# Forty matrix products without a reader in TensorE's order, around the end of the retention stage

## The chip, the cores and the metric

The kernel runs on one core of a Trainium2 chip. The metric is the device time of one launch in microseconds (us); lower is better. TensorE (PE in the profile) multiplies matrices into PSUM, VectorE (DVE) and ScalarE (ACT) read PSUM and compute, GpSimd (POOL) computes on SBUF alone, and SyncE (SP) issues most transfers.

## The reference, cut to what matters

Four blocks follow one another on x of 2 x 1024 x 128, each with its layer norm:

```python
x = L0_attn_x                                             # (2, 1024, 128)
x = _layernorm(x + _L0_attn_ref(x, Wq, Wk, Wv, Wg, Wo, gn_weight, gn_bias))   # retention, 8 heads, gated
x = _layernorm(x + _L0_ffn_ref(x, ...))                   # causal attention of 16 heads of 8, then 4 experts
x = _layernorm(x + _L1_attn_ref(x, ...))                  # full attention, 16 heads of 8
x = _layernorm(x + _L1_ffn_ref(x, weight))                # product with a ternary weight
```

The change lies where the first block ends and the second begins. Retention's last steps for one tile of 128 rows are: normalise the output per head, scale and shift it, multiply it by silu of the gate, multiply by Wo, add x. The second block's attention is a softmax:

```python
scores = jnp.einsum('bhqd,bhkd->bhqk', q, k) / np.sqrt(HEAD_DIM)
scores = jnp.where(causal, scores, -jnp.inf)
attn = jax.nn.softmax(scores, axis=-1)
out = jnp.einsum('bhqk,bhkd->bhqd', attn, v)
```

## The kernel before, in words

**Retention** goes over 16 tiles (0 to 15) of 128 rows in a software pipeline. Its last steps for tiles 14 and 15 are not in that loop. They are entries of the next stage's order, named D16a (the gate's product of tile 15, `gate_product`, L485), D16b (`project_out` of tile 14, the product with Wo, L495), D16c (`turn_normed` of tile 15, transposes, L504), D17a (`project_out` of tile 15) and D17b (VectorE alone: x is added and normalised, and the bank of the attention's sums is cleared). `project_out` of a tile waits for VectorE's product of the scaled output and the gate (`gated`, L542).

**The attention stage** treats 16 heads in groups of four, for queries in halves of 512 columns; one such piece is a "block pair" m, and it has 4 or 8 tiles of keys. A unit (m, j) is one such tile. The scores are computed twice. First come the maxima (entry A, two halves x = 0 and 1 for each unit): two products (L1413), where the unit lies on the diagonal four more with the mask (L1420), and a VectorE maximum over both banks (L1829). When a block pair's maxima are done, M transposes them (L1461), ScalarE copies them (L1732), GpSimd splits them into three bf16 parts (L1293 to L1296) and sends them by three transfers (L1303) into the queries' rows. Then come the scores that are used (entry S, L1481 and L1489; ScalarE's exponential L1667 follows) and the product with the values (entry V, L1515). The maxima run 8 units ahead of the scores at the start.

**The order** is one list made by `order()`, and each engine walks through it and takes the entries that concern it. It is a loop over steps s from -9: in each step and for each half x there is S of unit s (from s = 0), half of the step's maxima, and V of unit s - 1 (from s = 1); after both halves come the entries that `after` has for the step. Steps -8 to -1 have one unit of maxima each, units 0 to 7. `batch1_projections` gives retention's last entries their steps, and with them the first projections of the second block (hn, T0 L1427, Q L1434, lat L1442). TensorE executes strictly in this order. The maxima's products and many other entries share a ring of two pairs of PSUM banks (2 and 3, 0 and 1): each entry waits until the entry two before it has been read. S writes banks 4 to 6, V bank 7.

`identb` is a 128 x 128 bf16 plane of the constant `masks`, which holds 12 such planes.

Of the kernel before, what the change touches and what calls it, by code (L numbers as in the profile page):

```python
# [191 lines left out]
def build(nc, d, out, phases=5):  # L192
    ctx = ExitStack()
    with ctx:
# [7 lines left out]
        def bank(b):  # L202
            return PS[:, b, :]
# [14 lines left out]
        masks = A.tile(12, P, dtype=BF16)  # L218
        identb = masks[:, 9, :]
# [60 lines left out]
        lat, latT = [A.tile(QT, KV) for _ in range(2)], [A.tile(C, rows=KV) for _ in range(2)]  # L280
# [28 lines left out]
        hn = A.tile(NT, P + 1)  # L309
# [11 lines left out]
        rank, over, need, start = A.tile(NT, NE), A.tile(NE, NT), A.tile(NE), A.tile(NE)  # L321
# [88 lines left out]
        def ready(e, s, n):  # L410

            if n >= 1:
                e.wait_ge(s, n)
# [75 lines left out]
        def project_out(pe, i):  # L489

            pe.wait_ge(u_ready, i + 1)
            ready(pe, y_added, i)
            ready(pe, use_emptied, sum(at <= (i + 2, 1) for at in USES))
            for s in range(RH):
                ins = nc.tensor.matmul(bank(7)[:, 0:P], uu[:, s, :], wo[:, s, :],  # L495
                                       start=(s == 0), stop=(s == RH - 1))
            ins.then_inc(y_done, 1)
# [490 lines left out]
        def tiles(m):  # L988

            return QT if m < BLOCKS and m % 2 == 0 else NT  # L990

        def first_unit(m):
            return sum(tiles(k) for k in range(m))
# [15 lines left out]
        def scanned(u):  # L1009


            if u < AHEAD:
                return u - AHEAD
            if u < 2 * LEADS[0] - AHEAD:
                return (u - AHEAD) // 2
            if u < CROSS:
                return u - LEADS[0]
            if u < CROSS + NT:
                return CROSS - 7 + (u - CROSS) // 2
            return max(u - LEADS[1], CROSS - 7 + NT // 2)  # L1020
# [22 lines left out]

        def batch1_projections():

            at = [(-9, e) for e in (("D16a", 15), ("D16b", 15), ("hn", 2), ("T0", 2), ("D16c", 15), ("Q", 2), ("lat", 2),
                                    ("ls", 2), ("q_rot", 2))]
            at += [(-7, ("D17a", 15)), (-6, ("D17b", 15)), (-2, ("ln3", 3)),
# [3 lines left out]
            for m in (2, 3):  # L1052
                at += [(7 * m - 6 + 2 * d, ("q" + kind, m)) for d, kind in enumerate(("_part0", "_rem", "_part1", "_part2"))]
                at += [(10 * m - 10 + d, ("k" + kind, m)) for d, kind in enumerate(("_part0", "_rem", "_part1", "_part2"))]
            return at

        def order():

            after, scans = {}, {}
            for u in range(NU):
                scans.setdefault(scanned(u), []).append(u)
            for m in range(MS):
                end = first_unit(m + 1)
                after.setdefault(scanned(end - 1) + 1, []).extend([("M", m), ("split", m)])
                after.setdefault(end + 1 + O_LAG, []).append(("O", m))
                if m // 2 % NG == NG - 1:
                    bc = (m // 2 // NG, m % 2)  # L1070
                    after.setdefault(end + 1 + N_LAG, []).append(("N", bc))
                    after.setdefault(end + 1 + Y_LAG, []).append(("Y", bc))
            for step, e in batch1_projections():
                after.setdefault(step, []).append(e)
            for b in range(B):
                for step, e in experts_of(b):
                    after.setdefault(step, []).append(e)

            for step, e in ((-10, ("L", 0)), (-10, ("L", 1)), (-9, ("W", 0)), (-8, ("T", 0)), (-7, ("T", 1)),
                            (-6, ("P", 0)), (-5, ("P", 1)), (-4, ("R", 0)), (-3, ("R", 1)),  # L1080
                            (0, ("L", 2)), (2, ("Ta", 2)), (3, ("P", 2)), (4, ("R", 2))):
                after.setdefault(NU + step, []).append(e)
            assert max(map(len, scans.values())) <= HG // 2
            seq = []
            for s in range(min(after), NU + Y_LAG + 2):
                pairs = [("A", (u, x)) for u in scans.get(s, []) for x in range(2)]
                for x in range(2):
                    if 0 <= s < NU:
                        seq.append(("S", (s, x)))
                    seq += pairs[x * len(pairs) // 2:(x + 1) * len(pairs) // 2]  # L1090
                    if 0 < s <= NU:
                        seq.append(("V", (s - 1, x)))
                seq += sorted(after.get(s, []), key=lambda e: (e[0] != "put") + (e[0] == "split"))
            return seq + [("L", 3), ("Ta", 3), ("P", 3), ("R", 3)]
# [27 lines left out]
        def attention():  # L1122
# [246 lines left out]
            def _(pe):  # L1369
# [4 lines left out]
                for kind, k in order():  # L1374
# [11 lines left out]
                        gate_product(pe, k)  # L1386
                    elif kind == "D16b":
                        project_out(pe, k - 1)
                    elif kind == "D16c":
                        turn_normed(pe, k)  # L1390
                    elif kind == "D17a":
                        project_out(pe, k)
                    elif kind == "A":

                        u, x = k
                        m, j = us[u]
# [41 lines left out]
                    elif kind == "lat":  # L1438

                        taken(pe, "T0", k)  # L1440
                        for t in range(4):
                            ins = nc.tensor.matmul(bk[:, t * KV:(t + 1) * KV], hT[k % 2][:, t * P:(t + 1) * P], wdkv,  # L1442
                                                   start=True, stop=True)
# [7 lines left out]
                    elif kind == "V0":  # L1451

                        taken(pe, "KL", k)
                        for t in range(4):
                            ins = nc.tensor.matmul(bk[:, t * P:(t + 1) * P], latT[k % 2][:, t * P:(t + 1) * P], wuv,
                                                   start=True, stop=True)
# [5 lines left out]
                    elif kind == "S":  # L1462

                        s, x = k
                        m, kt = us[s]
# [7 lines left out]
                        q = HG * s + 2 * x  # L1473
# [19 lines left out]
                    elif kind == "V":  # L1493

                        u, x = k
                        m, kt = us[u]
# [17 lines left out]
                        for h in range(HG if o < end else 0):  # L1514
                            ins = nc.tensor.matmul(PS[h * VROWS:h * VROWS + VW, AV_BANK, o:end], V[:, b, kt, HG * g + h, :],  # L1515
                                                   Pr[u % PROBS][:, h, o:end],
                                                   start=(kt == 0 and x == 0), stop=(kt == tiles(m) - 1), skip_group_check=True)
# [14 lines left out]
                    elif kind == "Y":  # L1532
# [4 lines left out]
                        for t in range(QT):  # L1537
                            ins = nc.tensor.matmul(bk[:, t * P:(t + 1) * P], OT[:, c * C + t * P:c * C + (t + 1) * P],
                                                   wout, start=True, stop=True)
# [8 lines left out]
                    elif kind == "G":  # L1548
# [4 lines left out]
                        for t in range(NT):  # L1553
                            ins = nc.tensor.matmul(bk[:, t * NE:(t + 1) * NE], h2T[:, t * P:(t + 1) * P],
                                                   gate, start=True, stop=True)
                        ins.then_inc(ring_full, 1)
                    elif kind == "C":
# [5 lines left out]
                                         start=True, stop=False)  # L1563
                        for t in range(NT):
# [3 lines left out]
                                                   start=False, stop=t == NT - 1)  # L1568
# [24 lines left out]
                    elif kind == "y":  # L1593
# [3 lines left out]
                        for z in range(EM):  # L1597
                            ins = nc.tensor.matmul(bk[:, 0:P], hid[i % 2][:, z * P:(z + 1) * P],  # L1598
                                                   w2.rearrange("p m o -> p (m o)")[:, bass.ds(steer[b][i] + z * P, P)],
                                                   start=z == 0, stop=z == EM - 1)  # L1600
# [29 lines left out]
                    elif kind == "P":  # L1630
                        pe.wait_ge(t_quant, 1)
                        taken(pe, "T" if k < B else "Ta", k)
                        for t in range(QT):
                            ins = nc.tensor.matmul(bk[:, t * P:(t + 1) * P], t_xT[:, QT * k + t, :], tw,
                                                   start=True, stop=True)
# [431 lines left out]
```

## Time and profile before

| | us |
|---|---|
| median of 3 runs | 1054.89 |
| the runs | 1052.58, 1054.89, 1054.91 |
| the profiled execution | 1053.03 |
| its span | 1050.9 |

| engine | busy us | share of the span |
|---|---|---|
| PE | 903.7 | 86% |
| DVE | 775.0 | 74% |
| ACT | 662.1 | 63% |
| POOL | 381.6 | 36% |

TensorE's mean granted clock over the span was 0.949 of full speed. The profile also has the span in 40 slices, of 26.3 us each, the chain of work that ended last, and the instructions in order of time. A timeline line has the start, the time from start to end, engine, line, operation, output and input, the count, and in brackets how long the engine was idle before it and what ended that. A line marked `x16` stands for 16 instructions in a row.

### The profile page before, as it was taken

The page shows a single profiled execution, that of the slowest core. Times are in us where ns is not written, and L with a number is a line of the kernel's source. Part 1 is how long each engine was busy: PE and PEld are TensorE (multiplying, and loading weights), DVE is VectorE, ACT ScalarE, POOL GpSimd, SP SyncE. Part 2 cuts the span into 40 slices and gives each one's busy share as a digit, 9 for nine tenths or more (in the row PEclk, how much of TensorE's full clock was granted, in tenths as well). Part 3 has the DMA queues.
Part 4 walks back from the last instruction along what each step waited for, and adds up shares of the span by engine and source line. Part 5 has one row for each costly group of instructions (what it writes and reads, how often), then busy time and mean ns, then how long its engine had stood idle before and what let it go on. Part 6 is the DMA issues. An engine that isn't in the chain of part 4 may idle for free.

```text
span 1050.9 us, 22801 instructions
## 1 busy us (share of the span) xinstructions
PE 903.7 (86%) x9022; PEld 453.0 (43%) x9022; DVE 775.0 (74%) x1247; ACT 662.1 (63%) x1349; POOL 381.6 (36%) x577
## 2 busy tenths in 40 slices
PE   5999999998578789988798878889988999999872
PEld 3778777878323333344373322226422222222232
DVE  3667676775575668777458588796889999999855
ACT  2555565565236567765446656775767988988961
POOL 2754767766343431223444302242332112112110
PEclk8999999999867899999799999999999999999995
DMA  8000000200400043111320421022206000100000
GB/s 286 1 2 1 1 1 2 71 1 8 138 19 22 20 159 99 38 38 37 97 89 25 152 61 37 5 89 86 70 1 194 20 19 20 37 2 3 4 22 20
DMA packets 49341, 52.50 MB, mean 50 GB/s; under 512 B 8811, under 2 KB 40555, under 8 KB 49077
## 3 DMA queue, kind: packets, MB, share of 16 engines
q1 hardware_dynamic: 44948, 48.12, 14.9%
q0 software_dynamic: 4288, 2.94, 1.1%
q8 instruction: 72, 1.18, 0.5%
q14 instruction: 33, 0.26, 0.1%
HBM read 32.37 MB, written 19.68 MB: 50 GB/s over the span
## 4 chain that ended last, share of the span: by engine, by line
PE 50%; DVE 28%; ACT 8%; issue 7%; POOL 4%; DMA 2%; SPq 1%; DVEq 0%; ACTq 0%; POOLq 0%
DVE arena L1829 20%; PE banks L1515 10%; PE banks L1481 7%; PE banks L1413 4%; ACT arena L1667 4%; PE banks L740 3%; PE banks L485 3%; PE banks L495 2%; PE banks L1590 2%; PE banks L1598 2%; PE banks L673 2%; PE banks L735 1%; PE banks L699 1%; ACT arena L521 1%; PE banks L723 1%
## 5 line engine op out<-in xcount | busy, mean ns | idle before, releaser
L1829 DVE TENSOR_REDUCE arena<-banks 128x2 f32<-128x1024 f32 (+1 forms) x448 | 474.7, 1105 | 95.7 <-PE banks L1420 57.2
L1667 ACT ACTIVATE arena<-banks 128x512 f32<-128x512 f32 (+3 forms) x896 | 444.7, 550 | 145.2 <-PE banks L1481 80.2
L1515 PE MATMUL banks<-arena 128*9 128x256 f32 (+1 forms) x3328 | 259.5, 385 | 8.7 <-ACT arena L1680 6.2
L1481 PE MATMUL banks<-arena 61*128 61x512 bf16 (+4 forms) x896 | 170.9, 374 | 35.5 <-ACT arena L1667 29.1
L1413 PE MATMUL banks<-arena 56*128 56x512 bf16 (+3 forms) x896 | 168.8, 371 | 29.4 <-DVE arena L1829 26.2
L1293 POOL CAST arena<-arena 16x128 bf16<-16x128 f32 x32 | 9.0, 281 | 347.5 <-ACT arena L1732 343.6
L1481 PEld LDWEIGHTS banks<-arena 61*128 61x128 bf16 (+1 forms) x896 | 44.9, 93 | 202.1 <-ACT arena L1667 172.7
L1515 PEld LDWEIGHTS banks<-arena 128*9 128x9 f32 x3328 | 50.3, 89 | 137.0 <-issue 85.2
L1413 PEld LDWEIGHTS banks<-arena 56*128 56x128 bf16 x896 | 45.4, 96 | 54.3 <-DVE arena L1829 48.4
L1303 POOL DMA_DIRECT2D arena<-arena x96 | 55.2, 579 | 10.7 <-POOL arena L1296 9.2
L521 ACT ACTIVATE arena<-banks,arena 128x128 f32<-128x128 f32 x128 | 46.4, 478 | 0.5 <-PE banks L504 0.5
L1420 PE MATMUL banks<-arena 64*128 64x128 bf16 x576 | 46.2, 230 | 0.0
L383 POOL TENSOR_TENSOR arena<-arena 128x8 f32<-128x8 f32 (+1 forms) x29 | 45.1, 1557 | 2.4
L1333 POOL DMA_INDIRECT expert_rows<-arena x22 | 21.4, 973 | 56.9 <-DVE arena L1925 56.9
L511 ACT ACTIVATE arena<-banks 128x1024 f32<-128x1024 f32 x16 | 16.4, 1023 | 39.9 <-PE banks L740 39.9
L554 DVE TENSOR_TENSOR arena<-banks,arena 128x128 f32<-128x128 f32 x16 | 4.7, 291 | 47.0 <-PE banks L495 47.0
L1489 PE MATMUL banks<-arena 64*128 64x128 bf16 x512 | 38.4, 223 | 0.0
L529 ACT ACTIVATE arena<-banks 128x1024 f32<-128x1024 f32 x16 | 16.4, 1026 | 33.9 <-PE banks L485 32.5
L495 PE MATMUL banks<-arena 128*128 128x128 f32 x256 | 32.8, 283 | 5.0 <-DVE arena L542 5.0
L767 DVE TENSOR_TENSOR arena<-banks,arena 128x1024 f32<-128x1024 f32 x16 | 19.5, 1221 | 23.8 <-PE banks L673 23.7
L485 PE MATMUL banks<-arena 128*128 128x128 f32 x256 | 33.8, 287 | 2.6 <-DVE arena L770 2.6
L1420 PEld LDWEIGHTS banks<-arena 64*128 64x128 bf16 x576 | 29.6, 102 | 13.0 <-issue 2.5
(234 smaller groups left out, 1390.5 us busy)
## 6 DMA issues: line engine op xcount, KB each, us to landing
arena<-k_products SPq DMA_DIRECT2D x32, 224.0 KB
arena<-q_products SPq DMA_DIRECT2D x64, 112.0 KB
q_products<-arena SPq DMA_DIRECT2D x16, 384.0 KB, 3.4
k_products<-arena SPq DMA_DIRECT2D x16, 384.0 KB, 3.7
arena<-e_w SPq DMA_DIRECT2D x22, 256.0 KB, 3.3
arena<-arena POOLq DMA_DIRECT2D x96, 4.0 KB, 1.7
sorted_rows<-c_pads SPq DMA_DIRECT2D x2, 709.5 KB, 8.1
arena<-sorted_rows SPq DMA_DIRECT2D x2, 709.5 KB, 4.8
```

The source lines that it names most:

```text
L383: link(eng.tensor_tensor(y, v, epst[:, 1:2].to_broadcast(list(v.shape)), ALU.pow))
L485: ins = nc.tensor.matmul(bank(s // 4)[:, (s % 4) * P:(s % 4 + 1) * P], wg[:, s * P:(s + 1) * P], XT[:, i, :], start=True, stop=True)
L495: ins = nc.tensor.matmul(bank(7)[:, 0:P], uu[:, s, :], wo[:, s, :], start=(s == 0), stop=(s == RH - 1))
L521: ins = nc.scalar.activation(ga[:, s, :], bank(4 + s // 4)[:, (s % 4) * P:(s % 4 + 1) * P], ACT.Identity, scale=gn[:, 0, s:s + 1], bias=gn ...
L1303: g_.dma_start(rows, nmp[k % 2][:, i, :]).then_inc(mrow[k % 2], 16)
L1413: ins = nc.tensor.matmul(bank(first + par)[:, 0:hi - lo], Qs[k_][rows, qc, x, qo:qo + P], Ks[k_][rows, x, lo:hi], start=True, stop=not (di ...
L1420: ins = nc.tensor.matmul(bank(first + par)[:, o:o + P], masks[rows, one, :], masks[rows, two, :], start=False, stop=z == len(terms) - 1)
L1481: ins = nc.tensor.matmul(bank(S_BANK + (q + par) % SCORES)[:, o:C], Ks[n % NS][rows, x, kt * P:(kt + 1) * P], Qs[n % NS][rows, c, x, o:C], ...
L1489: ins = nc.tensor.matmul(bank(S_BANK + (q + par) % SCORES)[:, o:o + P], masks[rows, 2 + z, :], masks[rows, z, :], start=False, stop=z == 1)
L1515: ins = nc.tensor.matmul(PS[h * VROWS:h * VROWS + VW, AV_BANK, o:end], V[:, b, kt, HG * g + h, :], Pr[u % PROBS][:, h, o:end], start=(kt = ...
L1667: s_.activation(Pr[s % PROBS][:, h, o:C], bank(S_BANK + q % SCORES)[:, o:C], ACT.Exp) \
L1829: v_.tensor_reduce(of, two_banks, AX.X, ALU.max).then_inc(ring_dve, 1)
```

## The change

Entries `warm` are put into the order, which only TensorE takes. An entry `("warm", k)` issues k products of the bf16 plane `identb` (128 x 128) with 512 columns of `masks`, into bank 6. They wait for no semaphore and raise none, and nothing reads what they write. There are 8 between D16a and D16b, 2 behind the first unit's maxima (step -8), 6 before D17a (step -7), and 2 behind each half of the maxima of steps -6 to -1 (12 x 2 = 24): 40 products in all.

```diff
         def batch1_projections():
-            at = [(-9, e) for e in (("D16a", 15), ("D16b", 15), ("hn", 2), ("T0", 2), ("D16c", 15), ("Q", 2), ("lat", 2),
+            at = [(-9, e) for e in (("D16a", 15), ("warm", 8), ("D16b", 15), ("hn", 2), ("T0", 2), ("D16c", 15), ("Q", 2), ("lat", 2),
                                     ("ls", 2), ("q_rot", 2))]
-            at += [(-7, ("D17a", 15)), (-6, ("D17b", 15)), (-2, ("ln3", 3)),
+            at += [(-8, ("warm", 2)), (-7, ("warm", 6)), (-7, ("D17a", 15)), (-6, ("D17b", 15)), (-2, ("ln3", 3)),
...
                     if 0 <= s < NU:
                         seq.append(("S", (s, x)))
                     seq += pairs[x * len(pairs) // 2:(x + 1) * len(pairs) // 2]
+                    if -6 <= s < 0:
+                        seq.append(("warm", 2))
                     if 0 < s <= NU:
                         seq.append(("V", (s - 1, x)))
...
                     elif kind == "D16b":
                         project_out(pe, k - 1)
+                    elif kind == "warm":
+
+                        for _ in range(k):
+                            nc.tensor.matmul(bank(6), identb, masks[:, 4:8, :].rearrange("p m q -> p (m q)"),
+                                             start=True, stop=True)
```

## Rows read from the trace of the kernel before

**Rows 1.** The page's slices, TensorE's granted clock in tenths, 40 slices of the span.

```profile
PEclk8999999999867899999799999999999999999995
```

**Rows 2.** Windows; columns: stretch, PE, PEld, DVE, ACT, POOL busy (count), clock, DMA share, GB/s.

```profile
272.00:274.00 2.00, 0.37 (x12) 0.37 (x12) 0.98 (x8) 2.00 (x8) 0.68 (x2) 1.00 0.99 229
274.00:276.00 2.00, 1.19 (x18) 0.65 (x12) 1.61 (x4) 0.82 (x3) 1.67 (x6) 0.56 0.93 206
...
280.00:282.00 2.00, 2.00 (x21) 1.75 (x20) 0.04 (x1) 0.00 (x0) 0.52 (x1) 0.74 0.00 0
...
286.00:288.00 2.00, 0.78 (x4) 0.19 (x4) 1.97 (x4) 0.00 (x0) 0.00 (x0) 0.97 0.00 0
...
304.00:306.00 2.00, 1.67 (x26) 0.53 (x22) 2.00 (x2) 0.47 (x2) 0.00 (x0) 0.76 0.00 0
...
314.00:316.00 2.00, 0.77 (x6) 0.41 (x8) 0.73 (x1) 0.91 (x2) 0.00 (x0) 0.80 0.00 0
```

**Rows 3.** Timeline, 260 to 282 us: retention's drain, all engines.

```profile
260.39 1.95 PE L485 MATMUL banks<-arena 128*128 128x128 f32 x16
...
264.81 2.05 PE L495 MATMUL banks<-arena 128*128 128x128 f32 x16 [2.47 <-DVE arena L542]
...
273.63 0.23 PE L1413 MATMUL banks<-arena 56*128 56x128 bf16 x2 [2.17 <-DMA arena<-q_products]
...
274.50 0.40 PE L1413 MATMUL banks<-arena 56*128 56x256 bf16 x2 [0.35 <-DVE arena L1829]
...
275.11 0.42 PE L1420 MATMUL banks<-arena 64*128 64x128 bf16 x4
...
276.35 1.68 DVE L542 TENSOR_TENSOR arena<-arena 128x1024 f32<-128x1024 f32 x1
...
278.08 3.46 PE L495 MATMUL banks<-arena 128*128 128x128 f32 x16 [2.55 <-DVE arena L542]
```

**Rows 4.** Timeline, 282 to 295 us: the lead of maxima.

```profile
282.98 0.39 PE L1413 MATMUL banks<-arena 56*128 56x512 bf16 x2 [0.78 <-DVE arena L1829]
...
283.20 0.28 PE L1420 MATMUL banks<-arena 64*128 64x128 bf16 x4
...
287.52 2.35 DVE L1829 TENSOR_REDUCE arena<-banks 128x2 f32<-128x1024 f32 x2
...
289.92 0.29 PE L1413 MATMUL banks<-arena 56*128 56x128 bf16 x2 [0.75 <-DVE arena L1829]
...
290.47 0.76 DVE L1829 TENSOR_REDUCE arena<-banks 128x2 f32<-128x256 f32 x2 [0.60 <-PE banks L1420]
...
291.45 1.95 POOL L1303 DMA_DIRECT2D arena<-arena  x3 [0.31 <-POOL arena L1296]
291.60 3.76 DVE L1829 TENSOR_REDUCE arena<-banks 128x2 f32<-128x1024 f32 x4 [0.38 <-PE banks L1413]
...
294.01 0.40 PE L1413 MATMUL banks<-arena 56*128 56x256 bf16 x2 [0.52 <-DVE arena L1829]
```

**Rows 5.** Timeline, 294 to 315 us: the first units of scores.

```profile
294.66 0.61 PE L1481 MATMUL banks<-arena 59*128 59x512 bf16 x2
...
295.56 1.28 ACT L1667 ACT_TABLE_LOAD   x1 [6.08 <-PE banks L1489]
...
298.90 4.08 DVE L1829 TENSOR_REDUCE arena<-banks 128x2 f32<-128x768 f32 x4 [0.59 <-PE banks L1420]
...
302.80 0.64 PE L1413 MATMUL banks<-arena 56*128 56x512 bf16 x2
...
303.22 0.42 PE L1420 MATMUL banks<-arena 64*128 64x128 bf16 x4
...
303.69 2.36 DVE L1829 TENSOR_REDUCE arena<-banks 128x2 f32<-128x1024 f32 x2 [0.70 <-PE banks L1420]
...
314.63 0.39 PE L1481 MATMUL banks<-arena 59*128 59x512 bf16 x2 [2.48 <-issue]
```

**Rows 6.** A window of one microsecond in a later stretch of scores and values.

```profile
598.00:599.00 1.00, 0.62 (x8) 0.15 (x8) 0.00 (x0) 1.00 (x4) 0.50 (x2) 0.75 0.99 339
```

## The prediction

> **What bounds the kernel now.** Read the slices first: TensorE's granted clock is full nearly everywhere, and its longest low part is slices 11 to 14, from 263 to 368 us [rows 1]. Windows over that part give the edges. A window of 2 us at 0.56 was at half speed (1.2 instead of 2.4 GHz) for 0.88/0.5 = 1.76 us of its 2, so the clock fell at 274.2; by the same sum it rose at 281.0, fell at 287.9, rose at 305.0 and fell again at 315.2 [rows 2]. The change touches the first two low stretches, 6.8 and 17.1 us long, and stands between 262 and 294 us.
>
> Then read the timeline for what TensorE waits for. In the drain it stands 2.47 us ahead of D16b, 2.17 us for the first stack of queries, and 2.55 us ahead of D17a for VectorE's L542 [rows 3]. In the lead of maxima VectorE is the bound: its maxima take 2.35/2 = 1.18 us for each half of a unit, and TensorE's two products 0.39 [rows 4]. VectorE stands idle only around the narrow unit 5 (0.60 and 0.38 us), and in the first units of scores for 0.59 and 0.70 us behind products at half clock [rows 4, 5]. So the length of this part is: D16b, D17a and the stack's transfer, then VectorE, then TensorE and VectorE by turns.
>
> **What one added product costs.** No row has a bf16 product of 128 rows by 512 columns. A pair of 512-column products on the two halves of the array starts at 282.98, and the next thing streams at 283.20: 0.22 us at full clock [rows 4]. The same pair at half clock takes 302.80 to 303.22, 0.42 us [rows 5]. An added product streams as many columns through the whole array, so I take 0.22 and 0.42. Bounds: 0.39/2 = 0.20 below (the time of a pair shared out), 0.39 above at full clock [rows 4], 0.64 at half clock [rows 5]. All 40 at 0.22 are 8.8 us of TensorE; what matters is what they push.
>
> **The eight before D16b.** D16a ends at 260.39 + 1.95 = 262.34, D16b starts at 264.81 when L542 is done [rows 3]. Eight times 0.22 is 1.8 us in a gap of 2.47: nothing, with the clock full at 274 and no low slice ahead of it [rows 1, 2]. At 0.39 each they would take 3.1 and cost 0.65 us. They add no cover for the 2.17 us before the first maxima, which stays.
>
> **The two behind unit 0.** Unit 0 ends its streaming near 274.1, and unit 1 starts at 274.50 on VectorE's release [rows 3]. Two take 0.44 at full clock, so 0 to 0.1 us late; at half clock 0.84, so 0.4 us late. Unit 1's maxima stand ahead of L542 on VectorE, and L542 ahead of D17a, so what is lost here is on the path.
>
> **The six before D17a.** Unit 1 ends at 275.11 + 0.42 = 275.53, D17a starts at 278.08 [rows 3]. Six take 1.3 us at full and 2.5 at half clock; the gap is 2.55. Nothing in both cases. This is where I see the gain: D17a is the same sixteen products as D16b, 3.46 us at half clock against 2.05 at full [rows 3]. Either the clock does not fall at 274.2, or it falls and TensorE is then busy nearly without a break from 273.6 on, where before it was idle for 2.55 of 3.8 us; before, it took D17a itself (278.08 to 281.0) to bring the clock back. So D17a runs at 2.05 in both: **-1.4 us**. VectorE is behind it at once, with unit 2's maxima, so all of it moves the path.
>
> **The 24 in the lead.** At full clock half a unit is 0.22 (512 columns) to 0.45 us of streaming (0.22 and its mask products) plus 0.44, under VectorE's 1.18. The wide units 3, 4 and 6 cost nothing. Unit 5 has 128 columns and maxima of 0.38 us, and there TensorE decides: from its start at 289.92 to the maxima of unit 6 at 291.60 it was 1.68 us [rows 4]. Now: 0.17 (streaming, from unit 0's pace in rows 3) + 0.44 + 0.17 + 0.44 + 0.39 = 1.6 us. No change, the faster clock pays for the four products. In front of the first S the half unit of 256 columns and two products take 0.65 us, where the half unit alone took 294.66 - 294.01 = 0.65 at half clock [rows 4, 5]. No change again. If the transfers of the maxima rows (L1303) [rows 4] are what S really waits for, they move by the same 1.4 us, since M does.
>
> **The first units of scores.** They have no added products and only inherit the clock. S to the table load was 295.56 - 294.66 = 0.90 us [rows 5]; at full clock the same products take about 0.5. The next S and unit 9's products reach VectorE 0.4 us earlier against its 0.59 us of idle time, and 0.6 of its 0.70 us of idle at 303.69 goes, since the half unit ahead of it (from 302.80, mask products from 303.22) and the products before that shrink to half [rows 5]. At most 1.4 us together, if the clock holds from 288 to 305; none if it falls at 294. That it can fall there is seen at 598.5, in a stretch of scores with TensorE busy 0.62 [rows 6]. I take **-1.0 us**.
>
> What is late next: S of block pair 1 at 314.63, which waits 2.48 us for its own transfers [rows 5]. Their chain starts at maxima inside this part and moves along. The stretch of half clock from 315.2 follows from that wait and stays.
>
> Sum: -1.4 + 0.1 - 0.1 - 1.0 = **-2.4 us**, against 1053.03 (a span of 1050.9 and 2.1 around it), which gives 1050.6. The profiled execution is one of the fast ones: the four times shown are 1052.58, 1053.03, 1054.89 and 1054.91, with a mean of 1053.85. The low stretches lie differently in each execution, I suppose, and one more or less at half clock is what 2 us would be. I therefore set the sum against the mean: **1051.5 us**, 0.2% below it and 0.3% below the median shown.
>
> The Trainium skill speaks against a gain as fixed as this ("TensorE: Matmul & The Clock Gate", Part 1: The HAM clock gate): the monitor is not aligned with a kernel's start, so one and the same kernel goes cold and warm at different places from execution to execution. The spread of the four times agrees with that, but no run so far shows the clocks of two of them. By that rule the sum would be -1 in some executions and -4 or -5 in others, as in the rivals B and C.
>
> **Rivals.**
> B, the clock is held in the drain alone (20%): it falls again in the lead or at the first S. For it: the fall at 598.5 [rows 6]. Against it: the added products nearly double TensorE's work in the lead. Then -1.4 and a few tenths back for unit 5: -1.1, 1052.7.
> C, a low stretch beyond is missed too (13%): moved by 2.4 us, the wait before 314.63 lets the clock fall for a shorter time or not at all. In the 6.8 us from 315.2 the chain is mostly products at half clock, of which full clock would take back 2 us or so: -4.5, 1049.4. The same size results if some executions of before fall in the gap of 2.47 us ahead of D16b, which the eight products fill. Against it: nothing in that wait is changed.
> D, nothing arrives (13%): what is won is lost at a later change of the clock, or the clock does not answer to these products, which have no reader but stream like others: 1053.9.
> E, slower (9%): the clock stays at half in the lead. Then half a unit is up to 0.64 + 0.84 = 1.48 us against VectorE's 1.18, and narrow ones 0.32 + 0.84 against 0.38. Summed over the twelve halves: 5.6 us of streaming and 24 x 0.42 = 10.1 make 15.7 us where 13.1 passed (from D17a's end at 281.54 to 294.66), and with unit 1 late by 0.4: +2.9, 1056.8. It decides from the point where the clock is low at 281. Against it: D17a alone brought it back there before.
>
> **How the numbers follow.** My forecast has 45%, with its own range from 1050.0 to 1053.0. The range for 8 in 10 reaches over B and D and the nearer part of C: 1048.9 to 1054.6. No change is within 0.3%, 3.2 us, about what a measurement of this kernel can tell. My forecast lies near that edge: faster gets C and somewhat over half of the forecast's own part (0.42), slower most of E (0.08), the rest 0.50.
>
> **What would show it.** The clock in the window 278 to 280 should read 1.00 and D17a about 2.05 us; if D17a takes 3.4, the main term is wrong. The eight must end before L542 does. The clock should be full from 281 to 294, and the distance between maxima of wide units 1.18 us; if it is 1.4 or more, E holds. The time from the first S to S of block pair 1 was 20.0 us (294.66 to 314.63) and should be 19; if it is 20, B holds. Unit 5 to unit 6 should be 1.6 us. If these are met and the time is not 2 us lower, later changes of the clock decide (D), and a prediction from one execution's stretches was too narrow.

## The result and the profile after

The changed kernel takes 1048.34 us at the median of 11 executions (1044.99 to 1052.80) against 1053.11 us for the kernel before on the same chips (11 executions, 1050.27 to 1054.91). The ratio is 0.9959, with an interval from 0.9941 to 0.9978: 4.3 us faster. Two more timings of the same kernel gave 0.9968 (0.9950 to 0.9986) and 0.9958 (0.9940 to 0.9976). Over all of them its mean is 1048.3 us (34 executions, standard error 0.4; one disturbed execution of 1061 us is left out) and that of before 1052.1 us (112 executions, 0.2), so 3.8 us. The forecast was a gain of 2.4 us, to 1051.5 us, and 1048.34 lies below the range of 1048.9 to 1054.6.

The profiled execution of the changed kernel is the slowest of its 11, at 1052.80 us with a span of 1049.9, only 1.0 us under the span of before. What it shows is the place of the change. First the drain, in its timeline:

```profile
260.70 1.95 PE L485 MATMUL banks<-arena 128*128 128x128 f32 x16
...
262.70 1.67 PE L1394 MATMUL banks<-arena 128*128 128x512 bf16 x7
...
265.11 2.05 PE L495 MATMUL banks<-arena 128*128 128x128 f32 x16 [0.74 <-DVE arena L542]
...
275.16 2.74 PE L1394 MATMUL banks<-arena 128*128 128x512 bf16 x6
...
276.24 2.09 DVE L542 TENSOR_TENSOR arena<-arena 128x1024 f32<-128x1024 f32 x1
...
278.38 2.08 PE L495 MATMUL banks<-arena 128*128 128x128 f32 x16 [0.48 <-DVE arena L542]
```

L1394 are the added products (one of the first eight has no record in the trace). All lines behind the change have moved down by 7 in the source: L1413 of before is L1420 here, L1829 is L1836. TensorE still waits for L542 in both places, for 0.74 and 0.48 us where it was 2.47 and 2.55, so nothing is late for them: D16b starts 4.4 us and D17a 17.7 us behind D16a in both kernels. D17a takes 2.08 us where it took 3.46 [rows 3].

Then the lead of maxima and the way to the first S:

```profile
288.91 0.23 PE L1420 MATMUL banks<-arena 56*128 56x128 bf16 x2 [0.85 <-DVE arena L1836]
...
289.18 0.60 PE L1394 MATMUL banks<-arena 128*128 128x512 bf16 x2
...
289.72 0.23 PE L1420 MATMUL banks<-arena 56*128 56x128 bf16 x2
...
290.97 3.55 DVE L1836 TENSOR_REDUCE arena<-banks 128x2 f32<-128x1024 f32 x4 [0.43 <-PE banks L1420]
...
293.38 0.28 PE L1420 MATMUL banks<-arena 56*128 56x256 bf16 x2 [0.19 <-DVE arena L1836]
...
293.71 0.60 PE L1394 MATMUL banks<-arena 128*128 128x512 bf16 x2
...
294.25 0.39 PE L1488 MATMUL banks<-arena 59*128 59x512 bf16 x2
...
302.42 2.36 DVE L1836 TENSOR_REDUCE arena<-banks 128x2 f32<-128x1024 f32 x2 [0.70 <-PE banks L1427]
...
313.79 0.61 PE L1488 MATMUL banks<-arena 59*128 59x512 bf16 x2 [2.55 <-issue]
```

Two added products hold TensorE from 289.18 to 289.72, 0.27 us each. From unit 5 to unit 6's maxima it is 290.97 - 288.91 = 2.06 us, where before had 1.68 [rows 4], and from unit 7's second half to the first S 0.87 us, where before had 0.65 [rows 4, 5]. VectorE's idle time of 0.70 us ahead of the maxima at 302.42 is still there [rows 5].

The windows of both kernels show where the clock was low. The columns are the stretch, the busy time of PE, PEld, DVE, ACT and POOL with counts, the granted clock, the DMA share and GB/s. Before:

```profile
284.00:294.00 10.00, 3.97 (x33) 1.43 (x29) 8.76 (x13) 0.27 (x1) 3.75 (x9) 0.69 0.01 1
294.00:304.00 10.00, 8.53 (x70) 3.54 (x70) 8.00 (x9) 5.20 (x9) 4.11 (x13) 0.50 0.01 2
```

The changed kernel:

```profile
284.00:294.00 10.00, 7.13 (x50) 2.15 (x49) 8.70 (x12) 0.27 (x1) 4.78 (x10) 1.00 0.01 1
294.00:304.00 10.00, 7.60 (x76) 2.72 (x76) 8.55 (x9) 5.20 (x9) 3.06 (x11) 0.75 0.01 2
```

The lead is at full clock, as the page's slices of the changed kernel also say (the eleventh and twelfth read 9 and 8, where they were 8 and 6 [rows 1]):

```profile
PEclk8999999999987899999799999999999999999995
```

Half of the stretch behind the first S is at half clock again: a granted clock of 0.75 over 10 us. All five profiles of the changed kernel have such a fall, at 297 to 299 us.

### The profile page after: what moved, and what is told of

The parts are those of the page before. It is cut to its first block, busy times and chain, and to the rows that moved or that the text cites. A ratio compares the mean times of both kernels' runs of the same rounds, so it can differ in the third digit from the quotient of the medians.

```text
span 1049.9 us, 22877 instructions
## 1 busy us (share of the span) xinstructions
PE 912.9 (87%) x9058; PEld 454.7 (43%) x9062; DVE 775.8 (74%) x1247; ACT 662.0 (63%) x1349; POOL 380.4 (36%) x577
## 4 chain that ended last, share of the span: by engine, by line
PE 50%; DVE 27%; ACT 8%; issue 7%; POOL 3%; DMA 3%; SPq 2%; DVEq 0%; ACTq 0%; POOLq 0%
DVE arena L1836 19%; PE banks L1522 10%; PE banks L1488 7%; PE banks L1420 4%; ACT arena L1674 4%; PE banks L740 3%; PE banks L485 3%; PE banks L495 2%; PE banks L1597 2%; PE banks L1605 2%; PE banks L673 2%; PE banks L735 1%; PE banks L699 1%; ACT arena L521 1%; PE banks L723 1%
## 5 line engine op out<-in xcount | busy, mean ns | idle before, releaser
L1836 DVE TENSOR_REDUCE arena<-banks 128x2 f32<-128x1024 f32 (+1 forms) x448 | 475.1, 1106 | 93.0 <-PE banks L1427 56.0
L1488 PE MATMUL banks<-arena 61*128 61x512 bf16 (+4 forms) x896 | 170.8, 374 | 33.4 <-ACT arena L1674 28.6
L1420 PE MATMUL banks<-arena 56*128 56x512 bf16 (+3 forms) x896 | 168.1, 369 | 26.6 <-DVE arena L1836 23.4
L1420 PEld LDWEIGHTS banks<-arena 56*128 56x128 bf16 x896 | 45.1, 96 | 54.1 <-DVE arena L1836 47.3
L529 ACT ACTIVATE arena<-banks 128x1024 f32<-128x1024 f32 x16 | 16.4, 1025 | 34.0 <-PE banks L485 32.6
L767 DVE TENSOR_TENSOR arena<-banks,arena 128x1024 f32<-128x1024 f32 x16 | 19.6, 1222 | 24.2 <-PE banks L673 24.1
L485 PE MATMUL banks<-arena 128*128 128x128 f32 x256 | 34.2, 289 | 2.7 <-DVE arena L770 2.7
L673 PE MATMUL banks<-arena 128*128 128x512 f32 x64 | 33.1, 642 | 2.0 <-DMA arena<-c_gk 2.0
```

Of the source, the lines that this page charges most:

```text
L485: ins = nc.tensor.matmul(bank(s // 4)[:, (s % 4) * P:(s % 4 + 1) * P], wg[:, s * P:(s + 1) * P], XT[:, i, :], start=True, stop=True)
L673: ins = nc.tensor.matmul(bank(c), XT[:, n + 1, :], wqk[:, c * 512:(c + 1) * 512], start=True, stop=True)
L1420: ins = nc.tensor.matmul(bank(first + par)[:, 0:hi - lo], Qs[k_][rows, qc, x, qo:qo + P], Ks[k_][rows, x, lo:hi], start=True, stop=not (di ...
L1488: ins = nc.tensor.matmul(bank(S_BANK + (q + par) % SCORES)[:, o:C], Ks[n % NS][rows, x, kt * P:(kt + 1) * P], Qs[n % NS][rows, c, x, o:C], ...
L1836: v_.tensor_reduce(of, two_banks, AX.X, ALU.max).then_inc(ring_dve, 1)
```

## The experiments

I read three landmarks in each profile, the start of D16a, the first S and the first S of the second block pair, and beside them the distance between the third and the fourth M (there are 32, one for each block pair). "Place" is D16a to the first S plus from there to the S of the second block pair. "Low us" is the mean time at half clock per execution, 2 x (1 - granted clock) x span over the executions timed in that run. The kernels b_look1 and b_look2 are before once more, e_all, e_all2, a_look1 and a_look2 the changed kernel once more; the four with "look" have one execution each.

| kernel | D16a to S | S to S | place | third to fourth M | span | median us | low us |
|---|---|---|---|---|---|---|---|
| before | 34.3 | 20.0 | 54.2 | 32.6 | 1050.9 | | 114 |
| b_look1 | 34.8 | 19.6 | 54.4 | 32.4 | 1052.6 | | |
| b_look2 | 34.3 | 19.7 | 54.1 | 32.8 | 1049.5 | | |
| changed | 33.6 | 19.5 | 53.1 | 32.8 | 1049.9 | 1048.3 | 92 |
| e_all | 33.5 | 19.5 | 53.1 | 28.7 | 1048.1 | 1047.5 | 95 |
| e_all2 | 33.5 | 19.4 | 52.9 | 28.8 | 1044.9 | 1048.1 | 94 |
| a_look1 | 33.5 | 19.5 | 53.0 | 29.0 | 1043.3 | | |
| a_look2 | 33.5 | 19.4 | 52.9 | 29.0 | 1046.7 | | |
| e_eight | 34.9 | 19.6 | 54.5 | 32.3 | 1052.8 | 1052.9 | 109 |
| e_drain | 32.9 | 19.6 | 52.5 | 29.0 | 1047.1 | 1052.0 | 105 |
| e_lead | 34.9 | 18.0 | 52.9 | 28.9 | 1045.6 | 1051.5 | 104 |
| e_narrow | 34.5 | 19.2 | 53.7 | 28.6 | 1045.8 | 1053.7 | 114 |
| e_trim | 32.8 | 19.8 | 52.6 | 32.9 | 1047.0 | 1051.7 | 104 |
| e_fill | 33.5 | 19.3 | 52.8 | 28.5 | 1041.5 | 1045.6 | 79 |
| e_fill2 | 33.5 | 19.5 | 53.0 | 28.5 | 1042.5 | 1045.7 | 80 |
| e_filltrim | 32.8 | 19.3 | 52.1 | 28.5 | 1042.8 | 1045.9 | 82 |
| b_fill | 34.1 | 18.9 | 53.0 | 28.5 | 1043.8 | 1046.3 | 99 |
| b_fill9 | 34.9 | 20.0 | 54.9 | 29.4 | 1048.9 | 1051.8 | 111 |
| e_fillall | 35.1 | 18.3 | 53.4 | 28.5 | 1040.4 | 1043.0 | 70 |
| e_fillall2 | 33.6 | 19.4 | 52.9 | 28.5 | 1040.3 | 1042.8 | 65 |

**The parts alone.** The eight:

```diff
-at += [(-8, ("warm", 2)), (-7, ("warm", 6)), (-7, ("D17a", 15)), ...
+at += [(-7, ("D17a", 15)), ...
-                    if -6 <= s < 0:
-                        seq.append(("warm", 2))
```

> Only the eight products ahead of D16b. Theory A (the gain is the clock of the drain's end, the lead and the first units): the clock was full at D16b in the profiled execution, so nothing, -0.5 to +0.5 us. Rival B (many executions of before lose the clock in the gap of 2.47 us ahead of D16b and the profiled one was not among them): about -2 us, half of the whole gain of some 4.5 us. If all of the gain is something else than the clock, nothing can be said of this part.

Measured: ratio 0.9992 (0.9972 to 1.0013), low clock 109 us. D17a is at half clock in its profile. The gain of 0.8 us lies nearer to theory A than to the rival, but the interval reaches to -2.9 us, so this run alone does not rule out the 2 us of the rival. That the clock can fall in that gap at all is shown further down by b_look2.

The two and the six:

```diff
-(("D16a", 15), ("warm", 8), ("D16b", 15), ...
+(("D16a", 15), ("D16b", 15), ...
-                    if -6 <= s < 0:
-                        seq.append(("warm", 2))
```

> Only the two behind unit 0 and the six before D17a. Theory A: D17a at full clock, 2.05 to 2.1 us instead of 3.46, and the clock falls again in the lead: -1.4 us and no more. Rival B: the same or less, -1. A third theory C, that being at full clock at D17a shifts where the clock falls later on: between -1.4 and -4 us.

Measured: ratio 0.9987 (0.9959 to 1.0014). D17a takes 2.05 us, and D16a to the first S is 1.4 us shorter than in the profiled before, which is the whole of D17a. The clock then falls in the lead at 285 us. The interval, -4.3 to +1.5 us, holds -1.4 and zero alike, and theory C as well.

The 24 in the lead:

```diff
-(("D16a", 15), ("warm", 8), ("D16b", 15), ...
+(("D16a", 15), ("D16b", 15), ...
-at += [(-8, ("warm", 2)), (-7, ("warm", 6)), (-7, ("D17a", 15)), ...
+at += [(-7, ("D17a", 15)), ...
```

> Only the 24 in the lead of maxima. Theory A: D17a stays at half clock in most executions (3.46 us), the lead costs 0.65 us at unit 5 and before the first S as in the profile of the changed kernel, and the first units of scores gain up to 1.4 us from the clock: -0.8 us by itself. Rival D (the lead is what gives the rest of the gain, because a clock that is full at the first S also stays full over the next wait for rows at 315 us in many executions): -2.5 to -3.5 us.

Measured: ratio 0.9999 (0.9973 to 1.0026). Its profile separates price and gain. D16a to the first S is 0.65 us longer than before, which is what the 24 cost; the profiles of before differ among themselves by 0.6 us here, but the timeline of the changed kernel has the same cost at unit 5 (0.4 us) and ahead of the first S (0.2 us). In that execution the clock then stayed full from 281 to 311 us, and the way to the S of the second block pair is 2.0 us shorter, more than the 1.4 us that the forecast had as its most. The time over the whole does not settle between the theory and the rival: the interval is -2.8 to +2.7 us. The window behind the first S, which comes at 295.15 us there:

```profile
294.00:304.00 10.00, 6.79 (x91) 2.91 (x92) 9.26 (x11) 5.20 (x9) 3.86 (x13) 1.00 0.01 2
```

**Is it the clock?** The forty with 32 columns in place of 512:

```diff
-nc.tensor.matmul(bank(6), identb, masks[:, 4:8, :].rearrange("p m q -> p (m q)"),
+nc.tensor.matmul(bank(6)[:, 0:32], identb, masks[:, 4, 0:32],
```

> All forty products at their places, but with 32 columns instead of 512. Theory A: a product of 32 columns is no work for the clock; D17a is at half clock again and the time is that of before, 0 to +0.5 us. If the gain is not the clock but the instructions' presence or the order (rival E), the gain of some 4.5 us stays.

Measured: ratio 1.0011 (0.9985 to 1.0036), low clock 114 us, that of before. So forty instructions at these places do nothing by themselves, where with 512 columns the low clock is 93 us over all executions of the changed kernel. The rival named for this run, a gain of some 4.5 us, lies outside the interval (-1.6 to +3.8 us) and falls.

**The changed kernel again, and without six products.**

> The changed kernel unaltered, for a second profile, the granted clocks of more executions and a second value of the difference. If the gain is low-clock time avoided: before had some 114 us of its span at half clock on average, the changed kernel 92; the mean should again be near 92 and the time 3 to 4.5 us under before. If the first value of -4.3 us was partly chance, -2.5 us, with the three parts measured alone (-0.5, -1, 0) adding up.

Measured: ratio 0.9968 (0.9950 to 0.9986), low clock 95 us. The first value was not chance. The ratios of the three parts come to 2.3 us together, less than this, but their intervals are too wide to say that they do not add up.

```diff
-                    if -6 <= s < 0:
+                    if -6 <= s < 0 and s != -3 and (s, x) != (-1, 1):
```

> The changed kernel without the products behind the two halves of unit 5 and behind unit 7's second half (34 products left). In the profile of the changed kernel unit 5 to unit 6 took 2.06 us and the first S came 0.87 us after unit 7's second half; here about 1.65 and 0.6 us are expected with the clock full, 0.6 us less together. If the six are needed to hold the clock, the low stretch begins before the first S and the time is 1 us above that of the changed kernel. Either is below what the rounds can tell; the profile decides.

Measured: D16a to the first S 0.7 us shorter than with the six (0.6 expected), the place 0.4 us shorter. But the ratio is 0.9998 (0.9982 to 1.0015), 3 us above the changed kernel. The means are 1051.3 and 1048.3 us, with standard errors of 0.6 and 0.4. A kernel that is faster at the place of the change and 3 us slower over the whole says that the place does not hold the larger part.

**Later waits filled.** Products ahead of three later waits of TensorE, in the score bank that the waiting S writes next:

```diff
                     elif kind == "S":
...
+                        fill = {(4, 0): 8, (9, 1): 7, (16, 1): 11}.get((s, x), 0)
+                        if fill:
+                            ready(pe, exp_done, HG * s + 2 * x - 2)
+                        for _ in range(fill):
+                            nc.tensor.matmul(bank(S_BANK + (HG * s + 2 * x) % SCORES), identb,
+                                             masks[:, 4:8, :].rearrange("p m q -> p (m q)"), start=True, stop=True)
```

> The changed kernel with 26 more products in three later waits of TensorE: 8 ahead of the first S of the second block pair (wait of 2.55 us at 313.8), 7 and 11 ahead of the second half of S in steps 9 and 16 (2.12 us at 333.8, 3.12 us at 362.7), into the score bank that this S writes next. Theory A (time at half clock is the currency, 0.3 us for each us of it): the low stretches at 312 to 320, 333 to 344 and 360 to 368 us shrink from 24 us to under 8, the mean low time falls from 92 to about 76 us and the time by 4 to 5 us more. Rival: what follows those waits is bound by ScalarE and transfers, so the clock comes back and the time moves by less than 1.5 us.

Measured: ratio 0.9941 (0.9918 to 0.9963) over 7 executions, median 1045.6, low clock 79 us. Its profile has no low clock between 305 and 480 us. The gain over the changed kernel is 2 to 3 us, where the theory had 4 to 5 and the rival less than 1.5: neither was right.

With three more places, ahead of retention's first transposes, ahead of the first sorted tile, and ahead of the second batch's last transposes:

```diff
+                if n == 0:
+                    for _ in range(12):
+                        nc.tensor.matmul(bank(6), identb, masks[:, 4:8, :].rearrange("p m q -> p (m q)"),
+                                         start=True, stop=True)
...
+                        if k == (0, 0):
+                            for _ in range(12):
+                                nc.tensor.matmul(bk, identb, masks[:, 4:8, :].rearrange("p m q -> p (m q)"),
+                                                 start=True, stop=True)
...
+                        if k == B:
+                            for _ in range(14):
+                                nc.tensor.matmul(bk, identb, masks[:, 4:8, :].rearrange("p m q -> p (m q)"),
+                                                 start=True, stop=True)
```

> As the one with three filled waits, and besides 12 products ahead of the first transposes of retention (wait of 5.66 us at 18.6), 12 ahead of the first sorted tile (3.85 us at 511.7) and 14 ahead of the second batch's last transposes (4.49 us at 1020.6). Theory A: another 15 to 20 us of low clock less, and since at 18 to 25 us TensorE works on long f32 products, 3 to 5 us less time. Rival: 1 us or less.

> The changed kernel with products in all six later or earlier waits again, for which there are only six executions: 1043.0 to 1044.5 us, 7.5 to 9 us under before and 1.5 to 2.5 under the kernel with three filled waits.

Measured: 1043.0 and 1042.8 us, ratios 0.9929 (0.9902 to 0.9956) and 0.9908 (0.9883 to 0.9933), six executions each. This is the fastest version, about 9 us under before. Against the kernel with three filled waits it has 10 to 15 us less half clock and 2 to 3 us less time, somewhat less of both than the theory had and more than the rival. The first of its profiles also shows the price of being wrong: there the clock fell at 289.6, in the lead itself:

```profile
290.09 1.04 PE L1400 MATMUL banks<-arena 128*128 128x512 bf16 x2
291.06 0.29 PE L1426 MATMUL banks<-arena 56*128 56x128 bf16 x2
```

Two added products (L1400 in that kernel) then hold TensorE for 0.97 us, 0.48 each, and D16a to the first S is 35.1 us, 1.6 more than in the changed kernel.

**More profiles.** The same two kernels, one execution each.

> The kernel before, once more, for a profile of another execution. What is open: from D16a to the first S of the second block pair the profiles show 54.2 us before and 53.1 after, 1.1 us, while the medians differ by some 4. Theory P (the profiled executions were not typical: in most executions of before this part holds more half clock than in the profiled one, in most of the changed kernel less): here 54.5 us or more, D16b or the projections ahead of it at half clock in some. Theory Q (the rest of the gain lies behind 315 us): here 54.2 again, and the span behind the first S of the second block pair 2 us longer than that of the changed kernel.

> As the first look at the kernel before: 54.5 us or more by theory P, 54.2 by theory Q.

> The changed kernel, another execution. Theory P: from D16a to the first S of the second block pair 51.5 to 52.5 us, no low stretch between 284 and 308 us. Theory Q: 53.1 us again.

> As the first look at the changed kernel: 51.5 to 52.5 us by theory P, 53.1 by theory Q.

Measured: the place takes 54.1 to 54.4 us in three profiles of before and 52.9 to 53.1 in five of the changed kernel (e_all2 included). Theory P falls: the change gives 1.2 us there between the means, and 1.0 at the least between any two of these profiles. b_look2 shows the clock falling in the wait ahead of D16b, in one profile of three:

```profile
266.02 3.68 PE L495 MATMUL banks<-arena 128*128 128x128 f32 x16 [2.46 <-DVE arena L542]
```

Its place is not longer for it, although D16b took 1.6 us more. The products that follow wait for the first stack of queries, and that wait took up 1.3 us of the delay: it is 0.87 us where it was 2.17 [rows 3]:

```profile
274.67 0.23 PE L1413 MATMUL banks<-arena 56*128 56x128 bf16 x2 [0.87 <-DMA arena<-q_products]
```

What differs is further on. Here the window from 334 to 344 us and the fourth M, of b_look1:

```profile
334.00:344.00 10.00, 8.75 (x84) 4.67 (x86) 4.67 (x5) 4.85 (x13) 4.91 (x6) 0.66 0.00 1
```

```profile
349.57 0.28 PE L1461 MATMUL banks<-arena 128*16 128x128 f32 x1
```

and of a_look1:

```profile
334.00:344.00 10.00, 9.12 (x112) 4.53 (x108) 6.76 (x8) 5.18 (x15) 3.96 (x5) 1.00 0.01 2
```

```profile
345.74 0.28 PE L1468 MATMUL banks<-arena 128*16 128x128 f32 x1
```

The third M is at 317.14 and 316.77, so the two are 0.4 us apart there and 3.8 us at the fourth. In this stretch TensorE works on the second batch's projections (L1455 and L1434 of before) and gets 84 products done in the window at a granted clock of 0.66, 112 at 1.00. In all twenty profiles the distance is either 28.5 to 29.4 or 32.3 to 32.9 us. Of the three profiles of before all have the longer one, of the five of the changed kernel one, the execution of 1052.8 us. Over the thirteen profiles without products in later waits, whatever their kernel, the mean span is 1050.5 us in the six with the long distance and 1045.9 in the seven with the short one. No other stretch between two Ms differs so: M by M the means of the two groups are within 1 us elsewhere. The sum is then 0.2 ahead of D16a, 1.2 at the place and 2.9 from the third to the fourth M, which is 4.3 of the 4.4 us by which the mean spans of the two groups differ. Three and five profiles are few for such a sum; the runs of the next heading test it over more executions.

One thing separates the two outcomes in those thirteen profiles: how long behind the third M the low stretch around 315 us ends. It is 1.8 to 2.6 us in the seven with the short distance and 2.7 to 4.7 us in the six with the long one. In b_look1 the clock is back at 321.4 us, 4.2 behind the third M:

```profile
320.00:322.00 2.00, 2.00 (x22) 0.43 (x22) 0.50 (x2) 1.32 (x3) 1.65 (x3) 0.66 0.04 5
```

In a_look1 it is back at 319.4 us, 2.6 behind it:

```profile
318.00:320.00 2.00, 2.00 (x28) 0.53 (x24) 0.66 (x2) 1.29 (x3) 1.48 (x4) 0.66 0.00 0
```

The three profiles of before have 2.8, 4.2 and 4.7 us here, the five of the changed kernel 1.9 to 2.7. It is an order found in profiles after the fact, with a gap of 0.1 us between the two groups, and no run was made for it.

**Does the change earn the later part itself?**

> The kernel before with only the 26 products in the three later waits (8 ahead of the first S of the second block pair, 7 and 11 ahead of the second half of S in steps 9 and 16), none of the 40. The profiles show between the third and the fourth M either 28.6 or 32.6 us, in both kernels, by whether the clock falls in the wait at 333 us. Theory M (the change itself is worth 1.2 us at its place, and the rest of the medians' difference is how often that 4 us is paid in the executions of either kernel): here the 4 us are gone in all, so this kernel is only 1.2 us above the changed kernel with the same fills, about 1046.8. Theory N (the change is worth its 4 us whatever comes later): 1049.5, 4 us above it.

> The changed kernel with the same 26 products again, for the pair with the kernel before: 1045.6 by both theories, 1.2 (M) or 4 us (N) under the other of the pair.

Measured: 1046.3 and 1045.7 us at the median, ratios 0.9951 (0.9934 to 0.9968) and 0.9950 (0.9931 to 0.9969). The means are 0.8 us apart, with a standard error of 0.7. That agrees with theory M's 1.2 us, and with zero, but not with the 4 us of theory N. With the later waits filled the larger part of what the forty gain is gone.

> The changed kernel with the 26 later products, but without the six behind unit 5 and behind unit 7's second half. The profile of the kernel without these six showed 52.6 us from D16a to the first S of the second block pair against 53.0 with them, yet the medians were 4 us apart the other way. Theory M: that was the later stretch, so here it is 0.4 us faster than its twin, 1045.2. Theory N: the six hold the clock and it is 2 to 4 us slower, 1048 or more.

Measured: ratio 0.9952 (0.9935 to 0.9969). At the place it is 0.9 us shorter than its twin, over the whole no different. The means are 0.3 us apart with a standard error of 0.7, so theory N, 2 to 4 us slower, is out: what the trimmed kernel lost before was the later part.

```diff
-                        fill = {(4, 0): 8, (9, 1): 7, (16, 1): 11}.get((s, x), 0)
+                        fill = {(9, 1): 7}.get((s, x), 0)
```

> The kernel before with 7 products alone, ahead of the second half of S in step 9, the wait of 2.1 us at 333 us. Third to fourth M 28.6 to 29 us in the profile. If four in five executions of before pay 4 us there: -3 us at the median, with a smaller spread. If the stretch from 333 to 343 us is paid anyway: 0.

Measured: ratio 1.0007 (0.9990 to 1.0023). Its profile has the short distance, 29.4 us, and yet the median did not move. A miss: seven products in that wait alone do not give the 3 us. The times do lie closer together, 1048.5 to 1053.7 us, where 35 executions of before in the same rounds have 1045.2 to 1054.7. The mean low clock is 111 us where theirs is 113, so about as much half clock is left; whether at this wait or elsewhere, only one of the twelve executions has a profile to say.

> The changed kernel a third time. So far its 23 executions have a mean of 1048.7 us and the 93 of before 1051.9, 3.2 us apart, while its own place gives 1.2 us in all profiles and the pair with filled waits is 1.0 us apart. Theory M with chance (the later stretches fell differently in the few executions): the third value is -1 to -2 us. Theory M with a link (the changed kernel does pay the later stretches less often): -3 to -4 us again.

Measured: ratio 0.9958 (0.9940 to 0.9976). So the changed kernel has the gain in three sets of executions, and chance in few executions is out.

## Why the prediction was wrong

- **D17a at full clock, -1.4 us: right**, 3.46 to 2.08, and in the kernel with this part alone 1.4 us show at the first S. The clock did fall, from 275.1 to 278.5 us, and was back 0.1 us after D17a began. In the kernel with the eight alone, without the six, it fell at 273.8 and D17a took 3.79 us.
- **The eight and the six cost nothing: right.** The price of a product was low: 0.22 us at full and 0.42 at half clock forecast, 0.27 and 0.48 measured from one pair of them to the next work.
- **The 24 cost nothing: wrong by 0.65 us.** Unit 5 to unit 6's maxima took 2.06 us, not 1.6, and the first S came 0.2 us later behind unit 7. The terms that were too small are TensorE's streaming of a narrow half unit, taken as 0.17 us and measured as 0.27 (288.91 to 289.18), and the two products behind it, taken as 0.44 us and measured as 0.54 (289.18 to 289.72).
- **The first units of scores, -1.0 us: measured -0.3** between the means of the profiles (19.7 and 19.5 us from the first S to S of the second block pair). The clock fell again 4 to 5 us behind the first S in all five profiles. Rival B had named that. Where it held (the lead alone), the stretch gave 2.0 us against the profiled execution of before.
- **The place in sum: -2.4 forecast, -1.2 measured.**
- **The step that failed is "The stretch of half clock from 315.2 follows from that wait and stays", with all behind it moved along unchanged, at a price of nothing.** The runs show some 3 us there: the change gives 3.8 us over all executions and 1.2 at the place, and of the 3.8 only 0.8 (standard error 0.7) is left when the three later waits are filled. In the profiles it is mostly one piece. The 4 us from 333 to 343 us are paid in some executions and not in others, by the changed kernel in one profile of five and by before in three of three. Rival C, a low stretch beyond that is missed too, had the right form with 13% and 1049.4 us. I had it at 315 us and for an occasional execution; it is one stretch further on. The low stretch itself did stay in length, 6.8 us in all five profiles of the changed kernel, but not in its place: it begins 1.2 to 2.0 us ahead of the S of the second block pair, where in the three profiles of before it begins 0.2 to 1.7 us behind that S.
- The Trainium skill's rule, in "TensorE: Matmul & The Clock Gate", Part 1, that the monitor is not aligned with the kernel's start, was cited against a fixed gain, and the profiles agree: in the three of before the first fall behind D16a comes 13.8, 13.6 and 4.5 us behind it. I should have made it the base. The one profile of before that I had shows 108 us at half clock where the mean of its executions is 114. And I set my sum against 1053.85 us where before had 1053.11 beside the changed kernel: that is 0.7 of the 3.2 us between 1051.5 and 1048.3, the rest is the gain.

What stays open is the link: why a kernel that is 1.2 us earlier at 315 us misses the later stretch more often. Shown is that the outcome isn't the kernel's alone (the kernels with narrow products, with the drain alone and with the lead alone missed it in their one profile and had no gain clear of noise over their executions), that the larger gain vanishes when three waits are filled, and that filling the one at 333 us is not enough, which leaves open how much of the 3 us is this one stretch. The added products shift the low stretch around 315 us against the work, and the profiles order by where it ends; that this decides is argued, not shown.

## What to carry to other kernels

Read the granted clock before a gap is judged. The wait at 333 us is 2.1 us long, and the half clock behind it cost about 4 us in the executions that paid it. Products without a reader in TensorE's order took 0.27 us of TensorE each; inside a wait that costs no time, and where TensorE is the bound, as at a narrow tile, it costs in full.

Half clock has no single price. Within the executions of before, one us less of it went with 0.26 us less time; but the forty products with the later waits filled (b_fill against e_fill2) took away 18 us of it for 0.8 us of time, and the 26 in the later waits (before against b_fill) 14 us of it for 4.8 us. So the price depends on the place, and a mean over the kernel does not give it.

One profile shows one draw of these stretches: take three or four of each kernel and compare distances between landmarks before a gain is put down to a place.

## What was not expected of the hardware

One kernel's executions lie as far apart as 1045 and 1057 us, and the mean granted clock goes along with it (the correlation of time and time at half clock is 0.7 over the executions of before, 0.9 over those of all the other kernels). One stretch of 4 us that is paid or not is part of that; the run with seven products in the wait ahead of it does not allow to say how large a part. Forty products of 32 columns leave the time at half clock at 114 us, forty of 512 bring it to 93, and 64 more in six further waits to 65 to 70, with 9 us less time than before. And the same work behind the first S, with the same wait of 1.61 us for ScalarE in it, was followed by a fall of the clock at 299.0 us in the changed kernel, while in the kernel with the lead alone the clock stayed at 1.00 over the whole window from 294 to 304 us.
